# A three-stage perceiver block: the self-attention prologue over six PSUM banks with every projection in it, and a reordered cross-attention prologue

## What was changed

In the cross stage GpSimd clears the second stack, VectorE clears the first one later, where it cleared the second before, and ScalarE takes the second group of square roots after job 11 instead of job 7. In the self stage the entries of the prologue take turns in six banks (the ring's two and the four of the score tiles), the later ones in two as before; batch 3's seven pieces stand between the first four pairs of batch 1's maxima; `hi` and `lo` have four staging buffers, two of which lie in the first two `prob` tiles, so ScalarE waits for their stores before the first exponential; the lambda vectors are loaded from SyncE's queue; VectorE's steps of the prologue are in another order.

```diff
-        stack_zeroed = sem("stack_zeroed")
+        stack_zeroed = [sem(f"stack_zeroed{i}") for i in range(2)]
...
+            pool.memset(stack[1][:].bitcast(F32), 0.0).then_inc(stack_zeroed[1], 1)
...
-                for n in range(7 if i == 0 else 0):
+                for n in range(11 if i == 0 else 0):
                     take_job(n, job_bank(n))
-            for n in range(7, NPRO):
+            for n in range(11, NPRO):
                 take_job(n, job_bank(n))
                 if FIRST_TURN in first_tiles(n - 1):
...
-            dve.memset(stack[0][:].bitcast(F32), 0.0).then_inc(stack_zeroed, 1)
...
-            dve.memset(stack[1][:].bitcast(F32), 0.0).then_inc(stack_zeroed, 1)
+            dve.memset(stack[0][:].bitcast(F32), 0.0).then_inc(stack_zeroed[0], 1)
...
+def pieces_between(b, k):
+
+    if b == 0:
+        batch2 = [("T", 2, 0), ("QK", 2, 1), ("QK", 2, 2), ("QK", 2, 3), ("QK", 2, 4), ("V", 2, 5), ("V", 2, 6)]
+        return batch2[k // 2:k // 2 + 1] if k in (1, 3, 5, 7, 9) else batch2[k - 5:k - 4] if k > 9 else []
+    return [[("T", 3, 0), ("QK", 3, 1)], [("QK", 3, 2), ("QK", 3, 3)], [("QK", 3, 4), ("V", 3, 5)], [("V", 3, 6)]][k]
...
 def self_ring():
 
-    order = pieces_order(0) + pieces_order(1)
-
-    def pair(b, k):
+    first = pieces_order(0) + pieces_order(1)
+
+    def pair(order, b, k):
         order.extend([("M", 24 * b + 2 * k), ("M", 24 * b + 2 * k + 1)])
 
     for k in range(12):
-        pair(0, k)
-        if k in (1, 3, 5, 7, 9, 10, 11):
-            order.append(pieces_order(2)[(1, 3, 5, 7, 9, 10, 11).index(k)])
-    order.append(("N", 0))
+        pair(first, 0, k)
+        first.extend(pieces_order(2)[i] for _, _, i in pieces_between(0, k))
+    first.append(("N", 0))
     for k in range(4):
-        pair(1, k)
+        pair(first, 1, k)
+        first.extend(pieces_order(3)[i] for _, _, i in pieces_between(1, k))
+    then = []
     for b in range(B):
         for n in range(NEXP):
             if max_pair_at(b, n):
-                pair(*max_pair_at(b, n))
+                pair(then, *max_pair_at(b, n))
             if n == 9 and b + 1 < B:
-                order.append(("N", b + 1))
-            if piece_at(b, n) is not None:
-                order.append(pieces_order(3)[piece_at(b, n)])
+                then.append(("N", b + 1))
             if b > 0 and n == 3:
-                order.append(("R", b - 1))
+                then.append(("R", b - 1))
             if b > 0 and n == 5:
-                order.extend([("S", 2 * b - 2), ("S", 2 * b - 1)])
+                then.extend([("S", 2 * b - 2), ("S", 2 * b - 1)])
             if b > 0 and n == 7:
-                order.append(("C", b - 1))
-    return order + [("R", B - 1), ("S", 2 * B - 2), ("S", 2 * B - 1), ("C", B - 1)]
+                then.append(("C", b - 1))
+    then += [("R", B - 1), ("S", 2 * B - 2), ("S", 2 * B - 1), ("C", B - 1)]
+    return first, then
...
-    RING = 2
-    ORDER = self_ring()
-    SLOT = {entry: n for n, entry in enumerate(ORDER)}
+    FIRST, THEN = self_ring()
+    BANK = {entry: n % 6 for n, entry in enumerate(FIRST)}
+    BANK.update({entry: n % 2 for n, entry in enumerate(THEN)})
+    LAST = {}
+    BEFORE = {}
+    for entry in FIRST + THEN:
+        BEFORE[entry] = LAST.get(BANK[entry])
+        LAST[BANK[entry]] = entry
+    SCORE_BEFORE = [[e for e in FIRST if BANK[e] in (2 * i + 2, 2 * i + 3)][-2:] for i in range(2)]
...
-        hi = [sb(f"hi{i}", [P, 2, NQ], F32R) for i in range(2)]
-        lo = [sb(f"lo{i}", [P, 2, NQ], F32R) for i in range(2)]
...
+        stage = [sb(f"stage{i}", [P, 2, 512], F32R) for i in range(2)] + [prob[i][:].bitcast(F32R) for i in range(2)]
+        hi = [s[:, 0, :].rearrange("p (g t) -> p g t", g=2) for s in stage]
+        lo = [s[:, 1, :].rearrange("p (g t) -> p g t", g=2) for s in stage]
...
+        banks = [ring[0][:], ring[1][:]] + [score[i][:, j, :] for i in range(2) for j in range(2)]
...
+            for i in range(4):
+                sp.dma_start(lam_in[:, i, :], lambdas[i].rearrange("(o h) d -> o (h d)", o=1).broadcast_to([P, D]))\
+                    .then_inc(lam_loaded, 16)
...
-                sp.wait_ge(stored[k % 2], 32 * (k // 2 + 1))
+                sp.wait_ge(stored[k % 4], 32 * (k // 4 + 1))
...
+                if BEFORE[entry]:
+                    wait_read(BEFORE[entry])
+                return banks[BANK[entry]]
...
+                else:
+                    for entry in SCORE_BEFORE[n]:
+                        wait_read(entry)
...
             for k in range(12):
                 max_pair(0, k)
-                if k in (1, 3, 5, 7, 9, 10, 11):
-                    piece(2, (1, 3, 5, 7, 9, 10, 11).index(k))
+                for _, b, i in pieces_between(0, k):
+                    piece(b, i)
             turn_max(0)
             for k in range(4):
                 max_pair(1, k)
+                for _, b, i in pieces_between(1, k):
+                    piece(b, i)
             for b in range(B):
...
-                    if n >= 2:
-                        act.wait_ge(stored[n % 2], 32 * (n // 2))
-                    act.activation(hi[n % 2][:].rearrange("p g t -> p (g t)"), ring[SLOT["QK", n] % RING][:], ACT.Copy,
+                    if n >= 4:
+                        act.wait_ge(stored[n % 4], 32 * (n // 4))
...
-            for k in range(7):
-                piece(2, k)
+            for k in range(12):
+                for _, b, i in pieces_between(0, k):
+                    piece(b, i)
             take_max(0)
+            for k in range(4):
+                for _, b, i in pieces_between(1, k):
+                    piece(b, i)
+            for i in range(2):
+                act.wait_ge(stored[2 + i], 32 * B)
...
+            variances(0, 0, 2)
+            inverse_x(0, 0, 2)
+            normalize(0)
+            variances(1, 2, NT)
+            split(0)
+            split(1)
+            centre_values()
+            inverse_x(1, 2, NT)
+            normalize(1)
+            split(2)
+            split(3)
             dve.wait_ge(built, 8)
             dve.tensor_copy(ident_q[:], ident_f).then_inc(consts_set, 1)
             dve.tensor_copy(mask_q[:], mask_f).then_inc(consts_set, 1)
+            normalize(2)
+            split(4)
+            split(5)
...
-            normalize(2)
-            for n in range(4, 8):
-                split(n)
+            split(6)
+            split(7)
             normalize(3)
             for k in range(12):
                 max_pair(0, k)
-                if k in (3, 5, 7, 9):
-                    split(8 + (k - 3) // 2)
+                for kind, b, i in pieces_between(0, k):
+                    if kind == "QK":
+                        split(4 * b + i - 1)
             columns(0)
             dve.wait_ge(lam_exped, 1)
...
             for k in range(4):
                 max_pair(1, k)
+                for kind, b, i in pieces_between(1, k):
+                    if kind == "QK":
+                        split(4 * b + i - 1)
```

More of the change, by code:

```diff
@@ L407, in stack_keys @@
                 keys = slice(1024 * k, 1024 * (k + 1))
-                sp.wait_ge(stack_zeroed, i + 1)
+                sp.wait_ge(stack_zeroed[i], 1)
                 for r, part in enumerate((0, 1, 0)):
@@ L832, in max_pair_at @@
     return (c, k) if c < B else None
[L835 to L839, removed]
 def pieces_order(b):
@@ L950, in self_stage @@
         score = [psum(f"score{i}", [P, 2, 512]) for i in range(2)]
-        ring = [psum(f"ring{i}", [P, 512]) for i in range(RING)]
+        ring = [psum(f"ring{i}", [P, 512]) for i in range(2)]
         y = psum("y", [P, 2, NQ])
         dn = psum("dn", [P, 2, NQ])
+        banks = [ring[0][:], ring[1][:]] + [score[i][:, j, :] for i in range(2) for j in range(2)]
         w_loaded, wv_loaded, lam_loaded = sem("w_loaded"), sem("wv_loaded"), sem("lam_loaded")
@@ L963, in self_stage @@
         n_read, r_read, s_read, c_read = sem("n_read"), sem("r_read"), sem("s_read"), sem("c_read")
-        stored = [sem(f"stored{i}") for i in range(2)]
+        stored = [sem(f"stored{i}") for i in range(4)]
         loaded = [sem(f"loaded{i}") for i in range(STACKS)]
@@ L983, in store @@
                 for part, tile in enumerate((hi, lo)):
-                    sp.dma_start(parts[k // 4, k % 4, part].rearrange("(g p) t -> p g t", p=P), tile[k % 2][:].bitcast(F32))\
-                        .then_inc(stored[k % 2], 16)
+                    sp.dma_start(parts[k // 4, k % 4, part].rearrange("(g p) t -> p g t", p=P), tile[k % 4].bitcast(F32))\
+                        .then_inc(stored[k % 4], 16)
             def load(k):
                 b, i = k // 4, k % 4
-                sp.wait_ge(stored[k % 2], 32 * (k // 2 + 1))
+                sp.wait_ge(stored[k % 4], 32 * (k // 4 + 1))
                 if i == 0 and b < STACKS:
@@ L1117, in _, with wait_read @@
         def _(pe):
-            def free_slot(entry):
[L1120 to L1139, removed]
+            def wait_read(entry):
```

(72 more changed lines are left out.)

## The computation

```python
x = x + xattn(layernorm(x), ctx_1024, ctx_1024, mask, Wq, bq, Wk, bk, Wv, bv, Wo, bo)
x = x + attn(layernorm(x), q1_w, q2_w, k1_w, k2_w, v_w, c_w, lambda_q1, lambda_k1, lambda_q2, lambda_k2)
x = x + ffn(layernorm(x), combine_weights, top_idx, W1, b1, W2, b2)
# x: (4, 256, 256); ctx_1024: (4, 4096, 256); 16 heads of depth 16 in both attentions

# xattn: softmax(q k^T / 4 + mask * -1e9) v over 4096 keys, then @ Wo + bo
# attn (differential, causal, 256 positions):
q1, q2, k1, k2 = heads(x @ q1_w), heads(x @ q2_w), heads(x @ k1_w), heads(x @ k2_w)   # depth 16
v = heads(x @ v_w)                                                                    # depth 32
att1 = softmax(where(causal, q1 @ k1^T * scale, -inf))
att2 = softmax(where(causal, q2 @ k2^T * scale, -inf))
y = (att1 - lam * att2) @ v          # lam from the four lambda vectors
y = (y - mean(y)) / sqrt(var(y) + 1e-5) * (1 - LAMBDA_INIT)    # by head
return y.reshape(B, T, 512) @ c_w
```

## Baseline

| | |
|---|---|
| median of 3 runs | 1621.24 us (1617.62 to 1627.92) |
| the profiled execution's own time | 1616.21 us |
| its span | 1614.5 us |
| PE busy | 1425.4 us, 88% |
| DVE busy | 1030.0 us, 64% |
| ACT busy | 850.8 us, 53% |
| POOL busy | 344.0 us, 21% |
| mean granted TensorE clock | 0.942 |

### Its profile

How to read it: one execution, slowest core, us unless ns; L and a number is a source line. 1 busy time by engine, 2 the same in 40 slices (tenths; PEclk the granted TensorE clock), 3 DMA queues, 4 the chain that set the end, 5 groups by cost and what they waited for, 6 DMA issues and landing times. The chain is left out here.

```text
span 1614.5 us, 38539 instructions
## 1 busy us (share of the span) xinstructions
PE 1425.4 (88%) x16207; PEld 871.2 (54%) x16207; DVE 1030.0 (64%) x1754; ACT 850.8 (53%) x1146; POOL 344.0 (21%) x496
## 2 busy tenths in 40 slices
PE   4999999999999999999999995766777739989998
PEld 2445555555555555555555542333455428888887
DVE  6677777776777767777769922433455235666764
ACT  1347777766777666777767793211344523332231
POOL 3213333000332001331000003400233433222300
PEclk7999999999999999999999997866999969999999
DMA  7745555333455333554322102632120026322200
GB/s 263 247 155 197 184 172 178 122 108 96 156 181 175 96 107 109 174 186 149 107 69 80 41 1 94 211 113 74 55 89 15 17 94 198 97 65 75 69 1 27
DMA packets 83993, 187.58 MB, mean 116 GB/s; under 512 B 10264, under 2 KB 39800, under 8 KB 81784
## 3 DMA queue, kind: packets, MB, share of 16 engines
q1 hardware_dynamic: 68952, 140.56, 26.1%
q10 hardware_dynamic: 12000, 39.33, 7.9%
q0 software_dynamic: 2880, 5.38, 1.4%
HBM read 136.70 MB, written 47.97 MB: 114 GB/s over the span
## 5 line engine op out<-in xcount | busy, mean ns | idle before, releaser
L767 DVE TENSOR_REDUCE max_parts<-ring 128x1 f32<-128x512 f32 x1024 | 646.1, 685 | 223.3 <-PE ring L533 221.5
L690 ACT ACTIVATE prob<-score 128x1024 f32<-128x1024 f32 x512 | 521.4, 1025 | 125.3 <-PE score L575 124.8
L588 PE MATMUL low<-prob,val 128*17 128x256 f32 x4096 | 320.4, 385 | 0.3 <-ACT head_out L684 0.2
L533 PE MATMUL ring<-stack,qs 64*128 64x512 f32 x1024 | 281.4, 494 | 21.1 <-DVE max_parts L767 11.0
L533 PEld LDWEIGHTS ring<-stack,qs 64*128 64x128 f32 x1024 | 112.5, 183 | 234.3 <-DVE max_parts L767 136.0
L575 PE MATMUL score<-qs,stack 64*128 64x256 f32 x2048 | 229.2, 283 | 0.2 <-ACT prob L690 0.2
L575 PEld LDWEIGHTS score<-qs,stack 64*128 64x128 f32 x2048 | 212.2, 185 | 28.6 <-ACT prob L690 14.7
L314 POOL CAST k_part<-k_full 128x256 fp32r<-128x256 f32 x134 | 53.4, 398 | 375.4 <-ACT k_full L656 329.0
L497 PE MATMUL ring<-ctxr,weights 128*32 128x256 f32 x1792 | 117.2, 379 | 0.0
L1446 DVE TENSOR_REDUCE s_neg_max<-s_ring 128x2 f32<-128x512 f32 (+1 forms) x96 | 61.9, 686 | 71.9 <-PE s_ring L1195 69.7
L588 PEld LDWEIGHTS low<-prob,val 128*17 128x17 f32 x4096 | 68.0, 95 | 70.5 <-ACT prob L690 0.6
(11 more groups left out here) (208 smaller groups left out, 1958.1 us busy)
## 6 DMA issues: line engine op xcount, KB each, us to landing
stack<-k_parts SPq DMA_DIRECT2D x192, 256.0 KB
ctxr<-in_ctx ACTq DMA_DIRECT2D x72, 512.0 KB, 3.6
k_parts<-k_part SPq DMA_DIRECT2D x64, 512.0 KB, 4.0
e_w<-in_L_ffn_W SPq DMA_DIRECT2D x16, 1024.0 KB, 7.4
s_stack<-attn_parts SPq DMA_DIRECT2D x48, 256.0 KB, 4.0
attn_parts<-s_hi SPq DMA_DIRECT2D x16, 256.0 KB, 2.7
attn_parts<-s_lo SPq DMA_DIRECT2D x16, 256.0 KB, 4.0
qs<-q_parts SPq DMA_DIRECT2D x36, 64.0 KB
```

Source lines behind the costliest of these rows:

```text
L533: pe.matmul(bank[:], qs[64 * j:64 * j + ROWS, V % QU, pair, qh * P:(qh + 1) * P], stack[V % 2][64 * j:64 * j + ROWS, pair, chunk * 512:(ch ...
L588: mm = pe.matmul(acc[32 * hq:32 * hq + DH + 1, :], val[U // QU % 2][:, kt, 4 * (U % QU) + hq, :], prob[s % 4][:, hq % 2, hq // 2, :], star ...
L690: act.activation(prob[s % 4][:], score[s % 2][:], ACT.Exp).then_inc(exp_done, 1)
L767: dve.tensor_reduce(max_parts[:, 4 * j + 2 * pair + qh, chunk:chunk + 1], ring[SLOT["max", m] % RING][:], AX.X, ALU.max).then_inc(max_read, 1)
```

## On the chip

The kernel now needs 3.7% less time.

The changed kernel takes 1560.04 us (median of 4 runs, 1556.61 to 1561.94), against 1619.43 us for the kernel before on the same chip: ratio 0.9629, 95% interval 0.9602 to 0.9656, 59.4 us less.

A forecast was written before the change was run, and what follows sets the result against it. The prediction took PE to be held by starved starts, two-bank reader waits and batch 3's pieces in the exponentials. Cross prologue 4, self prologue 20 and exponentials 17 sum to 41 us, so 1580 us, range 1565 to 1600.

The forecast's parts named there:

- the prologue's term: Self prologue: six banks let PE run ahead; 63 us of work at clock 0.8 takes 79 us, first scores 20 us earlier.
- 20 idle us: Self prologue: PE idle 10 us at the start and about 10 us in leftover waits (first stack, turning maxima, last store).
- the price (16 us more at 1.0): Self prologue: at granted clock 1.0 it gives 16 us more; at 0.6 it gives nothing and about 16 us remain.
- The exponentials: Self stage's exponential phase: taking batch 3's seven pieces out of PE's chain saves 7 x 2.4, about 17 us.
- The cross prologue: Cross stage start: one clear off VectorE's head and the root behind job 11 let first key stores go earlier; 4 us.
- The way to the slower side: Self stage: bunched DMA and staged-store wait keep PE at 0.58, moved pieces cost 3.3 us; near 1625 us, slower 0.01.

## Review

### Why the prediction was wrong

**The main cause.** The self prologue ran PE over two PSUM banks, and in the stretch of the maxima PE waited 0.7 to 1.5 us at each turn for the reader of a bank. Six banks take these waits away, and with them the half-speed clock that they had caused: the same work takes 21.7 us at a granted clock of 1.00, where it took 58.1 us at 0.62. Put back on two banks, with all else of the change kept, the kernel takes 1609.8 us where the changed one takes 1560.0; the kernel before with six banks (and the lambda vectors loaded from SyncE's queue) takes 1575.9 us where it took 1619.3.

**The direction and the mechanism were right**: two banks made PE wait for each reader, six let it run ahead, and the changed kernel is faster. The size was too small: 41 us forecast, 59.4 measured, and 1560.04 us is below the low end of 1565.

**The step that failed is the prologue's term, by its granted clock.** The forecast took 63 us of work at full clock, granted about 0.8, so 79 us of busy time, with 20 idle us besides: 20 us saved. Measured from first transpose to first scores it is 111.9 us before and 73.3 after, so 38.6 saved. The work was well counted: PE busy times clock is 27.2 x 0.80 + 21.5 + 16.0 = 59 us. The clock was not: it was 0.80 only in the first 34 us and 1.00 in the 39 us after, so PE was busy for 64.7 us instead of 79. About 14 of the 18.6 us that I missed lie there, 4 to 5 of them because the work was 59 us and not 63, and some 10 by the clock. The rest is in the waits: with the 8.4 us ahead of the first transpose that the forecast had counted in, PE was idle for 17.0 us and not 20. I had taken a mean between the old clocks (0.58 to 0.81) and full speed, although nothing that I had in the rows tied it to 0.8, and I had named the price (16 us more at 1.0) without giving that case enough weight.

**The clock follows the waits.** That was the part that I treated as an open number. With two banks and extra matmuls in the waits, the clock in the stretch of the maxima is 1.00 (0.55 without them), and the kernel is 14.5 us faster for doing more, 1595.3 for 1609.8 us. The Trainium skill, "TensorE: Matmul & The Clock Gate", section "What's actually happening", says that the gate sets the clock by how busy PE has been recently; this run agrees. The same page's section "A second HAM failure mode: psum-queue depth-cycling" tells of a kernel whose turns through PSUM banks leave small idle times between groups of matmuls, so that its clock swings between the two levels. The kernel before agrees in kind, with waits of up to 1.5 us and a clock of 0.62 in the stretch of the maxima, but it swung little: cut into eleven slices, most of them 5 us long, the stretch shows 0.50 in eight and 0.82 to 1.00 in three.

**The exponentials: right.** The forecast took batch 3's seven pieces out of the exponentials, at 2.4 us each, 17 us; measured 15.4 us (166.8 to 151.4), and the kernel with the pieces put back between the exponentials has 166.2. What I did not see is that in the prologue these pieces cost almost nothing. I charged 13 us for them; without them there, the first exponential came only 2.1 us earlier, since PE then waits 12.2 us for the turned maxima, which stand in SyncE's queue behind batch 2's loads. So moving them is worth 9.4 us (1569.4 us with them back).

**The cross prologue: near in size, only half in its path.** The forecast was 4 us, from one clear taken off VectorE and a square root moved behind job 11. The trace has 4.4 by the first value projection and 5.5 by the output projection at the end of the stage. With the old cross stage and all else of the change the kernel takes 1563.6 us, 3.6 more, with intervals that overlap; but the traces of the three kernels with the old cross stage reach that output projection at 983.3 to 984.8 us, and the five with the new one at 978.1 to 979.0. PE's wait for the square root (3.1 us) went, but one of 3.0 us for the query copy, which waits behind the clear that VectorE makes there in both kernels, took its place. The gain is that the chain in front of the first stack starts 2.0 us earlier and gets to the stores sooner: the first maxima start at 35.7 us instead of 40.8.

**The staging buffers: of little weight.** Back at two of them the kernel takes 1561.2 us, within the spread of the changed one; ScalarE waits 27.8 us for stores, but with six banks PE is ahead of it, and the first exponential comes 4.6 us later in the trace.

**The way to the slower side did not come**, though its premise did. It had the bunched stores and loads put the DMA queue on the path and keep PE at 0.58. The stores and loads are bunched, with a DMA share of 0.87 in both late stretches (0.38 and 0.02 before), and PE is still busy for 21.5 of 21.7 us in the stretch of the maxima, at 1.00. ScalarE's wait for the staged stores ahead of the first exponential is there with 2.3 us, but from first scores to first exponential it is 1.6 us where it was 0.7.

**The hand-over between the stages** was 2.0 us shorter, and the change is not shown to be the cause. The last eight matmuls of the output projection took 1.99 us for 3.71, at a granted clock of 0.94 for 0.59 around them. With the old cross stage and the new self stage they took 3.73 us and the hand-over 24.3 us (24.3 in the kernel before), while the kernel before with six banks, its cross stage unchanged too, had 1.99 and 22.1 us. So 1.7 of the 2.0 us is the clock's level there, which differed between kernels with the same cross stage.

What stays open: the mixture-of-experts stage, unchanged, and the last outputs took 329.3 us in the changed kernel's trace, 3.6 more than before; the other traces have 325.5 to 328.9 us, and nothing here shows why.

### What to carry to other kernels

When a stretch shows a granted clock well below 1 and many short waits of PE for the readers of its banks, price both: the waits, and the matmuls that take twice their time. Here 15.4 of the 39.1 us in one stretch came back by the clock alone, so it was at least 40% of what two banks cost there. Banks that a later phase owns can serve the prologue, and when PE no longer waits for readers, look at what waits next (here the DMA queue in front of the first scores) and put independent work there, as it is nearly free.

### What the hardware showed that I had not expected

- Short waits were enough for the low clock. With two banks PE was busy for 40.0 of 60.8 us and no wait in the stretch was over 1.53 us, and the granted clock was 0.55. With 152 matmuls more in the waits, it was 1.00 and the busy time 39.8 us: the busy time did not grow by the extra matmuls. With six banks in the kernel before, one wait of 3.1 us was followed by 5 us at 0.50, with PE busy throughout.
- A clear on GpSimd can hold small work of VectorE. With the 6.92 us clear of the second stack on GpSimd, VectorE's scaling of 128x2 elements took 1.38 us where it had taken 0.10, and ended at 10.22 us, with the clear (10.20). The Trainium skill, "GPSIMD Engine Reference", section "1. Specifications", has GpSimd's SBUF interfaces shared with VectorE, with contention for VectorE's instructions in a 2-port mode or with two SBUF inputs; the trace agrees that VectorE was held, and no run here shows by which of the two. Here it cost nothing, since the clear taken off VectorE was worth more. In the self stage it did cost: VectorE's scaling of 128x32 elements took 5.03 us, ended at 1016.38 us as GpSimd's row of clears did (1016.34), and PE waited 5.5 us for the weights behind it, the longest wait left between first transpose and first scores. In the kernel before the same step took 0.62 us, also beside clears, so not each one holds it. The two rows of the cross stage, after the change:

```profile
3.28 6.92 POOL L354 MEMSET stack<- 128x8192 f32 x1
...
8.84 1.38 DVE L728 TENSOR_SCALAR bq_scaled<-weights 128x2 f32<-128x2 f32 x1 [5.69 <-DMA weights<-in_packed]
```
